# Two bias terms later in VectorE's order, the odd chunks' first gate with its terms swapped, and the last third gate in whole halves

## The diff under test

VectorE's list in the set-up gets the second and the third bias term later: behind the copies of turned tiles 7 and 8 instead of ahead of tiles 5 and 6. GpSimd's diagonals wait for the parked weights instead of the three bias terms, and ScalarE's parking of sum g waits for one, two or three bias terms according to g. In odd chunks the first gate sums its neighbour terms first and its own terms last. In the last chunk the third gate's first half is finished (neighbours, then own) ahead of the first hidden layer of chunk 0, and the second half follows it; before, both halves' neighbour terms came ahead of the hidden layer and both own terms behind it.

```diff
@@ gpsimd
-            pool.wait_ge(c_ready, 3)
+            pool.wait_ge(wc_parked, 3)
             for i in range(TILES):
                 diag_row(i)
@@ scalar, park_sum(g)
-                act.wait_ge(c_ready, 3)
+                act.wait_ge(c_ready, 1 if g < 3 else 2 if g == 3 else 3)
@@ vector
             bias_term(0)
             take_adj(4)
             low_own(0)
-            bias_term(1)
             take_adj(5)
             low_own(1)
-            bias_term(2)
             take_adj(6)
             low_own(2)
             take_adj(7)
+            bias_term(1)
             first_state(0)
             take_adj(8)
+            bias_term(2)
             first_state(1)
@@ tensor, gate_rz(K, n)
-                if n == 0:
+                if n == 0 and pos % 2 == 1:
+                    if t == 0:
+                        pe.wait_ge(uv0_split, (8, 16)[pos // 2])
+                    else:
+                        for c in (C11, C21):
+                            pe.wait_ge(uv_split[c], set_no(t, pos // 2, 1) + 1)
+                    gate_terms(K, n, (0, 1, 2, 3), True, False)
+                    pe.wait_ge(s_split, FT * (K + 1))
+                    gate_terms(K, n, (4, 5), False, True).then_inc(gate_summed, 1)
+                elif n == 0:
                     pe.wait_ge(s_split, FT * (K + 1))
                     gate_terms(K, n, (4, 5), True, False)
                     if t == 0:
-                        pe.wait_ge(uv0_split, (6, 8, 14, 16)[pos])
+                        pe.wait_ge(uv0_split, (6, 14)[pos // 2])
                     else:
-                        for c in ((C12, C22) if pos % 2 == 0 else (C11, C21)):
+                        for c in (C12, C22):
                             pe.wait_ge(uv_split[c], set_no(t, pos // 2, 1) + 1)
                     gate_terms(K, n, (0, 1, 2, 3), False, True).then_inc(gate_summed, 1)
@@ tensor, chunk(K), the final chunk
                     gate_h_uv(K, 0)
+                    gate_h_rs(K, 0)
+                    first_layer_hidden(0)
                     gate_h_uv(K, 1)
-                    first_layer_hidden(0)
-                    gate_h_rs(K, 0)
                     gate_h_rs(K, 1)
```

## The computation

```python
h = jnp.maximum(_layernorm(x, axis=-1), 0.0)          # x: 2048 x 256
# L0, five steps, Af = adj (2048 x 2048, 0/1) as float:
for _ in range(5):
    s_in = state @ in_W.T + in_b
    s_out = state @ out_W.T + out_b
    a_in = Af @ s_in
    a_out = AfT @ s_out
    a = jnp.concatenate([a_in, a_out, state], axis=-1)
    r = jax.nn.sigmoid(a @ r_W.T + r_b)
    z = jax.nn.sigmoid(a @ z_W.T + z_b)
    joined = jnp.concatenate([a_in, a_out, r * state], axis=-1)
    h_hat = jnp.tanh(joined @ h_W.T + h_b)
    state = (1.0 - z) * state + z * h_hat
out = jnp.tanh(state @ o1_W.T + o1_b) @ o2_W.T + o2_b
x = x + out
# then layernorm, relu and one layer: relu(h @ w_self.T + neighbour term), added to x
```

## The kernel as it stood

| what | value |
|---|---|
| time, median of 3 runs | 1096.09 us (1095.76 to 1097.82) |
| the profiled execution: its time, its span | 1094.79 us, 1093.0 us |
| PE busy | 1068.6 us, 98% of the span |
| DVE busy | 661.1 us, 60% |
| ACT busy | 381.9 us, 35% |
| POOL busy | 105.7 us, 10% |
| chain that ended last, by engine | PE 85%, DVE 10%, ACT 2% |
| mean granted TensorE clock | 0.992 of full speed |

### Profiler output for the unedited kernel

One profiled execution on the slowest core, in us unless ns is written; L12 is line 12 of the kernel. 1 busy time (PEld: TensorE's weight loads), 2 busy tenths in 40 slices (PEclk: granted clock), 3 DMA queues, 4 the chain that ended last, 5 costly groups with the idle time before them and its releaser, 6 DMA issues.

```text
span 1093.0 us, 13215 instructions
## 1 busy us (share of the span) xinstructions
PE 1068.6 (98%) x5431; PEld 526.5 (48%) x5431; DVE 661.1 (60%) x997; ACT 381.9 (35%) x576; POOL 105.7 (10%) x107
## 2 busy tenths in 40 slices
PE   7699999999999999999999999999999999999997
PEld 6454444444444444444444454444444444444475
DVE  6978977687467228724732863473287337426677
ACT  4867323134233223322322333232243322223344
POOL 1128090000030000000000000000000000400000
PEclk9899999999999999999999999999999999999998
DMA  9840000000000000000000000000000030000002
GB/s 341 318 151 1 1 1 1 1 1 1 1 1 1 1 1 1 1 1 1 1 1 1 1 1 1 1 1 1 1 1 1 1 116 5 1 1 1 1 1 78
DMA packets 9676, 28.24 MB, mean 26 GB/s; under 512 B 777, under 2 KB 4753, under 8 KB 7569
## 3 DMA queue, kind: packets, MB, share of 16 engines
q1 hardware_dynamic: 9616, 27.40, 6.9%
HBM read 25.30 MB, written 2.10 MB: 25 GB/s over the span
## 4 chain that ended last, share of the span: by engine, by line
PE 85%; DVE 10%; ACT 2%; SPq 1%; DMA 1%; issue 1%; DVEq 0%; ACTq 0%
PE psum L1710 39%; PE psum L1692 35%; PE psum L1603 6%; PE psum L1786 1%; DMA work<-adj_dram 1%; DVE psum L1191 1%; ACT Xv L878 1%; DVE psum L1190 1%; PE psum L1944 1%; SPq L378 1%; PE psum L1825 0%; DVE Xu L1000 0%; DVE work L1149 0%; ACT Xv L498 0%; PE psum L1589 0%
## 5 line engine op out<-in xcount | busy, mean ns | idle before, releaser
L1710 PE MATMUL psum<-work,W 128*128 128x512 f16 x2160 | 469.5, 379 | 1.3 <-DVE work L1180 1.3
L1710 PEld LDWEIGHTS psum<-work,W 128*128 128x128 f16 x2160 | 211.2, 98 | 255.2 <-ACT psum L638 1.7
L1692 PE MATMUL psum<-Xv,Lp 128*128 128x512 fp8e4 x896 | 197.0, 379 | 0.0
L1692 PE MATMUL psum<-Xu,Lp 128*128 128x512 fp8e4 x896 | 196.6, 379 | 0.0
L1692 PEld LDWEIGHTS psum<-Xu,Lp 128*128 128x128 f16 x896 | 87.6, 98 | 104.9
L1692 PEld LDWEIGHTS psum<-Xv,Lp 128*128 128x128 f16 x896 | 87.9, 98 | 103.4
L638 ACT ACTIVATE psum<-psum,biases,inv 128x512 f32<-128x512 f32 x80 | 60.0, 750 | 208.4 <-DVE psum L1191 208.4
L1174 DVE SCALAR_TENSOR_TENSOR work<-work,u_scale 128x512 f16<-128x512 f32 x48 | 36.4, 759 | 130.4 <-ACT work L615 130.4
L1190 DVE SCALAR_TENSOR_TENSOR psum<-work,c_gate,psum 128x512 f32<-128x512 f16 x120 | 89.9, 749 | 22.1 <-PE psum L1710 21.1
L1191 DVE SCALAR_TENSOR_TENSOR psum<-work,c_gate,psum 128x512 f32<-128x512 f16 x120 | 90.7, 756 | 4.3
L463 POOL TENSOR_TENSOR work<-work 128x512 f32<-128x512 f32 x16 | 20.8, 1301 | 705.9 <-ACT work L584 705.9
(11 more groups left out here) (177 smaller groups left out, 893.0 us busy)
## 6 DMA issues: line engine op xcount, KB each, us to landing
work<-adj_dram SPq DMA_DIRECT2D x16, 1024.0 KB, 7.5
Xv<-x_dram SPq DMA_DIRECT2D x8, 256.0 KB, 7.4
Xv<-x_dram SPq DMA_DIRECT2D x4, 512.0 KB, 8.2
out_dram<-Xv SPq DMA_DIRECT2D x8, 256.0 KB, 2.0
Xu<-L_gnn_r_W_dram SPq DMA_DIRECT2D x1, 768.0 KB, 6.8
Xu<-L_gnn_z_W_dram SPq DMA_DIRECT2D x1, 768.0 KB, 8.2
Xu<-L_gnn_h_W_dram SPq DMA_DIRECT2D x1, 768.0 KB, 9.7
Xu<-L_gnn_o_W_dram SPq DMA_DIRECT2D x2, 256.0 KB, 3.4
```

Of the source, the lines that this page charges most:

```text
L1692: last = mm(bank[SET_BANKS[d][b]], Lp[:, part, piece, i, :], moving(d, p, right, i), start=(fresh and i == 0 and part == HI), stop=(i == H ...
L1710: last = mm(b, W16[:, wp, q, k, m * P:(m + 1) * P], src, start=(first and i == 0 and j == 0), stop=(final and i == len(kts) - 1 and j == 2))
```

## A guess before measuring

TensorE, busy 98% of the span, was taken to bound the kernel, so only its removed waits count: 2.67 + 1.27 + 1.20 = 5.1 us, giving 1091.0 us, range 1089.6 to 1093.0.

## Measured

Faster: a run takes 0.52% less time than it did.

The changed kernel took 1089.89 us (median of 6 runs, 1088.56 to 1091.45), the kernel before 1095.31 us (6 runs, 1094.57 to 1097.82). The ratio is 0.9948 with a 95% interval of 0.9935 to 0.9962: about 5.4 us faster, inside the predicted range.

What follows compares the result with a forecast made beforehand.

Steps and rivals of the forecast that it cites:

- The set-up: Before the state's first turn: TensorE's whole 2.67 us wait goes; 5.4 us of bias terms fit VectorE gaps of about 6.3.
- Chunk 1: First gate: TensorE's 1.27 us wait for the own state's second half goes behind twelve neighbour matmuls of 2.6 us.
- In the other odd chunks nothing waits.: Odd chunks other than chunk 1: TensorE has no wait there, so no gain was counted.
- The end: Last state update: first half summed 3.7 us sooner, VectorE takes it at 1032.9 instead of 1034.3; 1.20 us wait goes.
- The way to a slower kernel: Set-up: moved bias terms delay turned tiles' copies, TensorE waits 5.4 us, other gains lost: about 1098.8 us; slower, chance 0.02.

Runs made afterwards that it cites:

- the set-up part alone: Kernel before with two bias terms later on VectorE and looser waits of GpSimd and ScalarE, gates as before: 1093.30 us against 1095.36, ratio 0.9981.
- the gate part alone: Kernel before with odd chunks' first gate neighbours first and the last third gate in whole halves, set-up as before: 1092.59 us against 1095.36, ratio 0.9971.

## Review

### Why the prediction was right

The measured cause: TensorE, busy 98% of the span, lost three waits for VectorE, and nothing else of size changed on its path. Aligned row by row, the trace of the changed kernel gains 2.85 us in the set-up, 1.43 us at chunk 1 and 1.37 us behind the last chunk, of 6.2 us in all. The medians differ by 5.4 us, against 5.1 us predicted. The 1091.0 us forecast was taken from 1096.09, the median of three runs, and six runs of the kernel before have 1095.31: the gain was met more closely than the time. With the set-up part alone the kernel gained 2.1 us (1095.36 to 1093.30), with the gate part alone 2.8 us (to 1092.59), together 4.8 us; the parts add up within the spread of the runs.

**The set-up: the wait of 2.67 us for the third own weight goes, and the bias terms fit into VectorE's gaps.** Right. The last split ended at 47.9 us (48.1 predicted), ahead of the turn at 49.66, and no copy of a turned tile made TensorE wait. Both halves of this part are needed. With the waits of ScalarE and GpSimd loosened and VectorE's order left, TensorE still waited until 52.56 us for the weight. With VectorE's order changed and ScalarE's park held back to two bias terms, TensorE waited 3.66 us for a cast instead. The prediction did not speak of ScalarE's wait, on which this depends.

**Its size is not fixed, and that was missed.** The old wait had a second function: it took up differences in TensorE's clock. In the profiled executions the granted clock rose from half to full level 4.8 to 8.1 us after TensorE's first turn behind ScalarE's casts (32.23 us in the kernel before). The kernel before needed 101.29 us from that turn to the start of chunk 0 with an early rise, and the kernel with only the gates changed needed the same 101.29 with a late one, its wait shrinking from 2.67 to 1.24 us. Without the wait, the same stretch took 98.44 us with an early rise and 99.59 with a late one. So the set-up gains 2.85 us or 1.70 us by when the clock rises, and the 2.1 us of the timed runs lies between. The Trainium skill, on the page "TensorE: Matmul & The Clock Gate" (What's actually happening), says that the number of slow matmuls at the start differs from run to run of one kernel; these traces agree, with 1.98 to 3.62 us for the same eight matmuls. It is not all that varies: over seven traces, of this kernel and its variants, that first turn began between 31.93 and 33.98 us, and the work from the first output layer to the end took 50.1 to 52.1 us. Which of these makes the medians differ by 5.4 us and the two profiled executions by 6.2 is not shown, since the timed runs have no trace.

**Chunk 1: the wait of 1.27 us goes behind the neighbours' twelve matmuls.** Right, and it measured 1.43. The prediction summed the waits as they are listed, and each costs 0.16 us more. A matmul here is recorded with 379 ns, but in a row the next starts after 216 ns (108 in 23.47 us); a listed wait begins only where the last one's record ends, so the 379 - 216 = 163 ns of overlap that is lost at each stop is missing from it. The Trainium skill, on the same page (Single matmul latency), has a formula for one bf16 matmul, by which an estimate for this size at the full clock is 379 ns; the mean of these f16 records is the same, though their ends are modelled and only the starts are a test. The size of this gain is not fixed either. With only the waits of ScalarE and GpSimd loosened TensorE waited 1.79 us here instead of 1.27, as the own state came 0.5 us later; it came as late in the changed kernel, whose twelve matmuls covered that too.

**"In the other odd chunks nothing waits."** Wrong by 0.2 us, for the same reason: a stop of about 0.16 us is listed as no wait at all. By the aligned rows the first step's chunk 3 gained 0.17 us and a later one 0.05; the first of them showed before only as 126 matmuls in 27.54 us that take 27.36 now (27.54 in all three traced kernels with the old gate order, 27.36 in all four with the new one).

```profile
214.99 27.54 PE L1710 MATMUL psum<-work,W 128*128 128x512 f16 x126
```

```profile
210.63 27.36 PE L1711 MATMUL psum<-work,W 128*128 128x512 f16 x126
```

**The end: VectorE takes the first half of the last third gate sooner, and about 1.2 us go.** Right, 1.37 measured, and for the reason given. In the kernel before, VectorE stood 1.36 us until TensorE had summed that half:

```profile
1034.27 0.76 DVE L1190 SCALAR_TENSOR_TENSOR psum<-work,c_gate,psum 128x512 f32<-128x512 f16 x1 [1.36 <-PE psum L1710]
```

In the changed kernel VectorE began that half's degree terms at 1028.24 us; set against the 4.59 us by which everything ahead was already earlier, that is 1.44 us sooner (1.4 predicted). The half had been summed 3.8 us before, so VectorE's own list set the moment. One term was mis-sized without harm: the half was predicted to be summed 3.7 us sooner, and by the aligned rows it was 5.2 us (at 1024.46 instead of 1034.2 less 4.59), the twelve matmuls of the hidden layer and the twelve of the other half that used to stand ahead. An order that ends the first half 2.6 us later, but still ahead of the hidden layer, kept about two thirds of it, 0.9 of the 1.37 us: TensorE waited 0.28 us instead of 1.20, and that because the tanh then stood behind the hidden layer's activations. So most of the gain comes from summing the half ahead of the hidden layer, and an undivided half is not needed for it.

**The way to a slower kernel**, copies of turned tiles held back by the bias terms for 5.4 us, did not come: the copies were late by at most what TensorE's turns had in hand, and VectorE was back to waiting for turns at 65.5 us.

### What to carry to other kernels

When one engine is busy nearly all the time, list its waits and for each the last instruction that ended it; work that another engine does ahead of that instruction and that nobody needs yet is worth moving behind it, together with the semaphores of third engines that hang on the moved work. Count a matmul engine's wait with the overlap lost at the stop, and compare aligned rows of two traces for stops that no list shows. A wait behind a variable start (a clock that rises early or late) hides that variation, so what its removal brings is a range, not the listed number.

### What the runs showed of the hardware

TensorE's clock also fell behind some waits and not behind others. It stayed at the full level behind 2.67 us in the kernel before and behind 1.24 us with the gates changed alone (granted 1.00 from 53 to 55 us in both, the last column but two), and fell to half behind 2.18 us with only the waits loosened (granted 0.50 from 53 to 55 us) and behind 3.66 us with the park held back. Each fall cost 1.6 to 1.7 us beside the wait itself. What decides it these runs do not show. So the wait that the change removed may have cost some runs of the kernel before more than its 2.67 us; the one trace of that kernel does not show it.

```profile
53.00:55.00 2.00, 2.00 (x18) 1.16 (x17) 1.24 (x3) 2.00 (x5) 2.00 (x5) 1.00 0.39 74
```

```profile
53.00:55.00 2.00, 2.00 (x17) 1.18 (x16) 1.23 (x3) 2.00 (x3) 2.00 (x4) 1.00 0.50 111
```
